# Long cross attentions: keys and values projected by fp32 matmuls from two context buffers instead of split fp32r matmuls

## The edit

The high and low parts of context and weights are gone, with the instructions of GpSimd and VectorE that make them. Keys (both stages) and values (cross3) are projected by fp32 matmuls straight from the loaded context and the loaded weights: two matmuls per chunk of keys instead of six, two per tile of 128 values instead of six. The context has two buffers and a semaphore for each; the loads of batches 0 and 1 are issued at the start of a stage, and that of batch b (2 or more) once TensorE has projected all of batch b - 2.

```diff
@@ -787,34 +787,31 @@
             def __init__(self, order, slot, loads, biased, shared):
                 self.order, self.slot, self.loads, self.biased, self.shared = order, slot, loads, biased, shared
                 self.nj = H // 2
...
+                self.loaded = (load0, load1)
                 W = self.WIDE
 
                 self.VG = HG * self.VH + (HD - 1 if shared else 0)
                 self.VW = 2 * self.VG
-                nw = K2 if shared else 2 * K2
                 ends = []
-                self.ctx, self.st = carve((K2, W), (64,), ends=ends)
+                ctx0, self.st = carve((K2, W), (64,), ends=ends)
                 assert ends[0] <= ROUNDED_AT, ends
                 ends = []
-                (xlo, xhi, self.stacks, self.q_low, qhi, qlo, whi, wlo,
-                 self.halves) = carve(
-                    (K2, W), (K2, W), (4, W), (4, 4 * S), (4, N), (4, N), (nw, D), (nw, D), (2 * 2 * HD,),
-                    memory=rounded, ends=ends)
+                (self.stacks, self.q_low, qhi, qlo, self.halves) = carve(
+                    (4, W), (4, 4 * S), (4, N), (4, N), (2 * 2 * HD,), memory=rounded, ends=ends)
                 self.q_all = hT_rounded[:, :].rearrange("p (a n) -> p a n", a=4)
-                self.xT = {"hi": xhi, "lo": xlo}
                 self.q = {"hi": qhi, "lo": qlo}
-                self.w = {"hi": whi, "lo": wlo}
-                self.v = carve((KT * self.VW + HD,), (KT * self.VW + HD,), start=ROUNDED_AT + ends[0])
+                *self.v, ctx1 = carve((KT * self.VW + HD,), (KT * self.VW + HD,), (K2, W), start=ROUNDED_AT + ends[0])
+                self.ctx = (ctx0, ctx1)
                 self.heads = []
                 for v in self.v:
                     groups = v[:, 0:KT * self.VW].rearrange("p (t g w) -> p t g w", t=KT, g=K2)
@@ -847,11 +844,10 @@
 
             def pe_k(self, pe, b, m, c, into):
                 a, w = self.span(c, "k")
-                pe.wait_ge(self.x_lo, 4 * self.U(b) + c + 1)
-                for n, (i, x_) in enumerate(THREE):
-                    for k in range(K2):
-                        ins = pe.matmul(bank(into, w), self.w[i][:, k, m * P:(m + 1) * P], self.xT[x_][:, k, a:a + w],
-                                        start=(n == 0 and k == 0), stop=(n == 2 and k == K2 - 1))
+                pe.wait_ge(self.loaded[b % 2], 32 * (self.U(b) // 2) + 32)
+                for k in range(K2):
+                    ins = pe.matmul(bank(into, w), wp[self.slot][:, 1, k, m * P:(m + 1) * P],
+                                    self.ctx[b % 2][:, k, a:a + w], start=(k == 0), stop=(k == K2 - 1))
                 ins.then_inc(self.k_psum, 1)
 
             def nv(self, b):
@@ -872,13 +868,13 @@
                                             start=True, stop=True)
                     ins.then_inc(self.v_psum, 1)
                     return
+                pe.wait_ge(self.loaded[b % 2], 32 * (self.U(b) // 2) + 32)
                 for kt in range(2 * i, min(2 * i + 2, KT)):
                     n = self.TILES[kt]
-                    for q, (x_, j) in enumerate(THREE):
-                        for k in range(K2):
-                            ins = pe.matmul(ps[0:n, into, (kt % 2) * D:(kt % 2 + 1) * D],
-                                            self.xT[x_][:, k, kt * P:kt * P + n], self.w[j][:, K2 + k, :],
-                                            start=(q == 0 and k == 0), stop=(q == 2 and k == K2 - 1))
+                    for k in range(K2):
+                        ins = pe.matmul(ps[0:n, into, (kt % 2) * D:(kt % 2 + 1) * D],
+                                        self.ctx[b % 2][:, k, kt * P:kt * P + n], wp[self.slot][:, 2, k, :],
+                                        start=(k == 0), stop=(k == K2 - 1))
                 ins.then_inc(self.v_psum, 1)
 
             def pe_scores(self, pe, b, j, which):
@@ -955,7 +951,6 @@
                                             W[:, 0, k, quad * 64:(quad + 1) * 64], hT[:, k, :],
                                             start=(k == 0), stop=(k == K2 - 1))
                     ins.then_inc(self.q_psum, 1)
-                pe.wait_ge(self.w_ready, self.order + 1)
                 for c in range(4):
                     self.pe_k(pe, 0, 0, c, 4 + c)
                 for i in range(3 if self.shared else 4):
@@ -1010,20 +1005,15 @@
             def sp(self, sp, s, ctxT):
                 sp.wait_ge(stage_done, s)
                 for b in range(B):
-                    if self.U(b):
-                        sp.wait_ge(self.x_lo, 4 * self.U(b))
+                    if b >= 2:
+                        sp.wait_ge(self.k_psum, 8 * self.U(b - 1))
+                        if not self.shared:
+                            sp.wait_ge(self.v_psum, self.nv(b - 1))
                     for k in range(K2):
-                        sp.dma_start(self.ctx[:, k, :], ctxT[b, k * P:(k + 1) * P, :]).then_inc(self.loaded, 16)
-
-
-            def pool_x(self, pool, b):
-                pool.wait_ge(self.loaded, 32 * self.U(b) + 32)
-                for c in range(4):
-                    if b:
-                        pool.wait_ge(self.k_psum, 8 * self.U(b - 1) + 4 + c + 1)
-                    a, w = self.span(c, "k")
-                    pool.tensor_copy(self.xT["hi"][:, :, a:a + w], self.ctx[:, :, a:a + w]).then_inc(self.x_hi, 1)
+                        sp.dma_start(self.ctx[b % 2][:, k, :], ctxT[b, k * P:(k + 1) * P, :])\
+                            .then_inc(self.loaded[b % 2], 16)
+
 
             def pool_q(self, pool, b, m):
                 if b:
@@ -1051,16 +1041,8 @@
                 pool.drain().then_inc(self.v_ones, 1)
                 if self.shared:
                     pool.tensor_copy(self.halves, const("fold")).then_inc(self.halves_ready, 1)
-                pool.wait_ge(wp_loaded[self.slot], 64 * self.loads)
-                kv = wp[self.slot][:, 1:2 if self.shared else 3, :, :].rearrange("p a k n -> p (a k) n")
-                pool.tensor_copy(self.w["hi"], kv)
-                pool.drain()
-                pool.tensor_tensor(self.w["lo"], kv, own(self.w["hi"]), ALU.subtract).then_inc(self.w_ready, 1)
-                self.pool_x(pool, 0)
                 pool.wait_ge(self.q_ready, 4 * self.order + 4)
                 for b in range(B):
-                    if b:
-                        self.pool_x(pool, b)
                     for m in range(K2):
                         self.pool_q(pool, b, m)
 
@@ -1148,12 +1130,6 @@
 
-            def dve_x(self, dve, b, c):
-                a, w = self.span(c, "k")
-                dve.wait_ge(self.x_hi, 4 * self.U(b) + c + 1)
-                dve.tensor_tensor(self.xT["lo"][:, :, a:a + w], self.ctx[:, :, a:a + w],
-                                  own(self.xT["hi"])[:, :, a:a + w], ALU.subtract).then_inc(self.x_lo, 1)
-
             def dve_k(self, dve, b, m, c, at):
                 a, w = self.span(c, "k")
                 dve.wait_ge(self.k_hi, 8 * self.U(b) + 4 * m + c + 1)
@@ -1192,8 +1168,6 @@
 
             def dve(self, dve, s):
                 dve.wait_ge(stage_done, s)
-                for c in range(4):
-                    self.dve_x(dve, 0, c)
                 for quad in range(4):
                     dve.wait_ge(self.q_psum, 4 * self.order + quad + 1)
                     qf = self.acc
@@ -1215,8 +1189,6 @@
                         self.dve_max(dve, J)
                         if j == 1 and b:
                             self.dve_rows(dve, b - 1)
-                        if 1 <= j <= 4 and b + 1 < B:
-                            self.dve_x(dve, b + 1, j - 1)
                         if b or j:
                             for c in (2, 3):
                                 self.dve_turn(dve, J - 1, c)
```

More of the change, by code:

```diff
@@ L789, in __init__ @@
                 self.nj = H // 2
-                names = ("weights_split", "q_psum", "q_split", "q_blocks", "ctx_loaded", "x_high", "x_low", "k_psum",
+                names = ("q_psum", "q_split", "q_blocks", "ctx_loaded0", "ctx_loaded1", "k_psum",
                          "k_high", "k_low", "v_psum", "v_kept", "s_psum", "max_ready", "exp_done", "pT_psum",
@@ L795, in __init__ @@
                     XSEM.update({n: sem("cross_" + n) for n in names})
-                (self.w_ready, self.q_psum, self.q_ready, self.qbd_ready, self.loaded, self.x_hi, self.x_lo,
+                (self.q_psum, self.q_ready, self.qbd_ready, load0, load1,
                  self.k_psum, self.k_hi, self.k_lo, self.v_psum, self.v_kept, self.s_psum, self.max_ready,
```

## What the kernel has to compute

```python
K = _split(k @ Wk.T + bk)        # k = v = ctx_1024: (8, 1601, 256)
V = _split(v @ Wv.T + bv)        # layer 2: Q, K and V use one matrix Wq, no biases, so K == V
scores = einsum('bhqd,bhkd->bhqk', Q, K) / sqrt(16)
out = einsum('bhqk,bhkd->bhqd', softmax(scores), V) @ Wo.T
```

## The kernel as it stood

| | |
|---|---|
| Median of 3 runs | 3131.7 us (3127.3 to 3136.28) |
| Profiled execution, its own time | 3135.72 us |
| Its span | 3133.9 us |
| cross2, from the stage's first matmul | 1539.9 to about 2040 us of the span |
| cross3, from the stage's first matmul | about 2296 to 2830 us of the span |
| 1700 to 1760 us (in cross2): busy PE, DVE, ACT, POOL | 55.74, 43.32, 38.56, 9.70 us; granted clock 1.00 |
| 2550 to 2600 us (in cross3): busy PE, DVE, ACT, POOL | 45.41, 34.03, 30.98, 9.10 us; granted clock 1.00 |
| L853, key projection | 768 matmuls, 188.0 us busy |
| L879, value projection of cross3 | 624 matmuls recorded |

### Its profile

The page is one execution under the profiler, slowest core; times in us unless marked ns, Lnnn a source line. Parts: engine busy times, 40 slices in busy tenths (PEclk is TensorE's granted clock), DMA queues, the critical chain, the costliest instruction groups (busy, mean ns, idle before and its releaser), DMA issues.

```text
span 3133.9 us, 49446 instructions
## 1 busy us (share of the span) xinstructions
PE 2530.9 (81%) x20314; PEld 2012.7 (64%) x20314; DVE 1838.2 (59%) x3455; ACT 1204.9 (38%) x1974; POOL 433.7 (14%) x307
## 2 busy tenths in 40 slices
PE   6999999372728278769889999779979999974799
PEld 4888887241414147458677777659967777762698
DVE  6656552727282827457667676447656666643665
ACT  3333331212111122232266666434336666643243
POOL 1212210404040400110121111010021111100000
PEclk9999999676768679879999999879989999985899
DMA  3001000200101001023101000012211000001221
GB/s 109 22 22 43 22 28 1 72 19 27 42 4 46 0 30 61 21 75 101 42 23 44 23 26 20 24 59 81 68 43 43 23 23 27 18 2 60 81 81 34
DMA packets 74791, 124.50 MB, mean 40 GB/s; under 512 B 5797, under 2 KB 56263, under 8 KB 74568
## 3 DMA queue, kind: packets, MB, share of 16 engines
q1 hardware_dynamic: 74568, 121.34, 11.5%
HBM read 120.80 MB, written 0.52 MB: 39 GB/s over the span
## 4 chain that ended last, share of the span: by engine, by line
PE 57%; issue 16%; DVE 16%; ACT 6%; DVEq 2%; POOL 1%; DMA 0%; POOLq 0%; SPq 0%; ACTq 0%
PE ps L910 7%; PE ps L1407 6%; PE ps L381 5%; PE ps L1384 4%; PE ps L928 4%; PE ps L391 4%; ACT w L1112 3%; PE ps L853 3%; DVE scratch L1839 3%; PE ps L895 3%; PE ps L237 2%; DVE scratch L1842 2%; PE ps L879 2%; PE ps L896 2%; PE ps L245 2%
## 5 line engine op out<-in xcount | busy, mean ns | idle before, releaser
L381 PE MATMUL ps<-rounded 128*128 128x512 f32 x1416 | 336.5, 396 | 17.9 <-DVEq L497 12.4
L910 PE MATMUL ps<-consts,w 128*128 128x128 f32 (+1 forms) x1664 | 275.0, 279 | 78.0 <-DVE w L1183 40.0
L381 PEld LDWEIGHTS ps<-rounded 128*128 128x128 f32 x1416 | 267.2, 191 | 78.5 <-DVEq L497 12.5
L1175 DVE TENSOR_REDUCE scratch<-ps 128x1 f32<-128x512 f32 (+1 forms) x512 | 262.7, 569 | 49.4 <-PE ps L896 43.9
L391 PE MATMUL ps<-rounded 128*128 128x256 f32 x2232 | 276.0, 284 | 11.6 <-DVE rounded L560 8.3
L391 PEld LDWEIGHTS ps<-rounded 128*128 128x128 f32 x2232 | 272.0, 192 | 18.9 <-DVE rounded L560 10.1
L910 PEld LDWEIGHTS ps<-consts,w 128*128 128x128 f32 (+1 forms) x1664 | 197.3, 141 | 134.1 <-issue 67.1
L1112 ACT ACTIVATE w<-ps 128x512 f32<-128x512 f32 x256 | 152.9, 597 | 321.1 <-PE ps L910 321.1
L1183 DVE COPY w<-ps 128x512 f32<-128x512 f32 (+1 forms) x256 | 125.2, 489 | 236.1 <-PE ps L910 235.0
L1117 ACT ACTIVATE w<-ps,scratch 128x512 f32<-128x512 f32 (+1 forms) x384 | 255.5, 706 | 9.4 <-DVE scratch L1177 6.3
L430 ACT ACTIVATE hn<-ps,cols 128x512 f32<-128x512 f32 x154 | 106.0, 689 | 265.9 <-PE ps L381 263.7
(11 more groups left out here) (307 smaller groups left out, 4502.3 us busy)
## 6 DMA issues: line engine op xcount, KB each, us to landing
scratch<-in_ctxT SPq DMA_DIRECT2D x32, 801.0 KB, 5.2
w<-in_w_l SPq DMA_DIRECT2D x34, 512.0 KB, 4.4
w<-in_w_l SPq DMA_DIRECT2D x17, 1024.0 KB, 7.9
scratch<-in_ctx SPq DMA_DIRECT2D x24, 512.0 KB, 5.1
w<-in_w_l SPq DMA_DIRECT2D x27, 256.0 KB, 3.0
w<-in_fc_w SPq DMA_DIRECT2D x8, 512.0 KB, 4.5
w<-in_mproj_w SPq DMA_DIRECT2D x4, 1024.0 KB, 8.2
w<-in_gate_l SPq DMA_DIRECT2D x8, 512.0 KB, 4.2
```

What stands on the lines that cost most here:

```text
L381: ins = pe.matmul(bank(bk), w[ii][:, k, m * P:(m + 1) * P], self.hT[jj][:, k, :], start=(n == 0 and k == 0), stop=(n == 2 and k == K2 - 1))
L910: ins = pe.transpose(ps[0:n, 4, i * P:(i + 1) * P], self.p[J % 2][:, kt * P:kt * P + n], ident)
L1175: dve.tensor_reduce(part[:, c:c + 1], bank(c, self.WIDTHS[c]), AX.X, ALU.max)
```

## Expected

The prediction took the chain of waits to run almost wholly through TensorE, with the projections on it. Projections +33 us, subtraction -5 and stage starts -14.5 gave about +14 us: 3146 us, range 3124 to 3161.

## Timing with the edit

Change in run time: +0.47%.

The changed kernel takes 3144.44 us (median of 8 runs, 3143.86 to 3153.21) where the kernel before took 3131.49 us (median of 8, 3126.36 to 3137.13): 1.0047 times as long, 95% interval 1.0034 to 1.0061, so 13 us or 0.47% slower. The predicted time was 3146 us. Two of the eight runs of the changed kernel took 3152.55 and 3153.21 us, the other six 3145.50 us or less.

What follows compares the result with a forecast made beforehand.

Steps and rivals of the forecast that it cites:

- The price of an fp32 matmul: TensorE projections: a chunk of keys 1.41 to about 1.72 us, a pair of value tiles 1.42 to about 1.74 us.
- How much of it lies on the path: Steps of cross2 and cross3: 68 key chunks +21 us, about 35 value pairs +11, the rest +1; sum +33 us.
- the chunk beside VectorE's work at a batch's end: Steps at a batch's end: some 14 of about 90 full key chunks are hidden there and cost nothing.
- those beside a wait for ScalarE: Steps with a wait for ScalarE: 8 of about 90 full key chunks are hidden there and cost nothing.
- The starts of the stages: Stage starts: keys no longer wait for the split, -6.5 us in cross2 and about -8 us in cross3.
- the -5 us for the steps: Each batch's second step: the 1.13 us low-part subtraction leaves the chain, TensorE's chunk takes over; 0.34 us x 14 counted.
- The forecast of the other side: Whole kernel: PE's extra 0.3 us mostly hidden, VectorE's 1.13 us won fully, some 22 us won, 3110 us; faster 0.17.

## Looking back

### Why the prediction was right

The forecast was 3146 us, slower by 14 us, and the kernel takes 3144.44 us, slower by 13 us (0.47%). The main cause is the one forecast: TensorE itself takes longer for the projections, and it sets the pace of nearly every step. In the chain of waits a 512-column chunk of keys went from 1.41 us (six fp32r matmuls) to 1.72 us (two fp32 matmuls, four records), and a pair of value tiles from 1.42 to 1.73 us. Fewer instructions, but more time.

- **The price of an fp32 matmul** was read from the feed-forward part of the same trace, where fp32 records followed each other every 0.43 us at 512 columns and every 0.22 us at 256. That gave 1.72 us for a chunk and 1.74 us for a pair; 1.72 and 1.73 were measured.
- **How much of it lies on the path** was forecast as +33 us: 68 full chunks and about 35 pairs, with the chunk beside VectorE's work at a batch's end and those beside a wait for ScalarE hidden. The chain of the kernel before does hold 68 full chunks and 35 pairs. With the fp32 matmuls alone, the split still made and waited for, the two stages grew by 31.5 us. A batch of cross2 went from 55.42 to 56.95 us, which is five times 0.31 (five of six full chunks). A batch of cross3 went from 59.57 to 62.73 us: nine times 0.31 (four chunks, five pairs), and 0.4 us in its first step, where ScalarE's work ends last before and after and covers a chunk and a pair.
- **The starts of the stages** were forecast to win 6.5 and 8 us, because keys need no split first. From the stage's first matmul to the first score it is now 25.0 us instead of 31.3 in cross2 and 26.7 instead of 34.6 in cross3.
- **The one term that was off** is the -5 us for the steps, from the subtraction that leaves VectorE's chain at each batch's second step. It came to nothing. The chain holds it in 13 steps (14 were counted). With the split taken out of the steps and fp32r kept, a batch does win 0.36 us, about 5 us in all; with fp32 the chunk in that step adds 1.91 us to the chain behind the small row matmuls, not 1.72, and the step is as long as before (3.80 us from the row matmuls to the last transposes, 3.84 us before by way of VectorE). Putting the split back into the changed kernel left its batches at 56.95 us. That whole step of the sum was 5 us too hopeful.
- **The forecast of the other side** (3110 us, the extra time hidden behind ScalarE and VectorE, and the 1.13 us won in full) needed slack on TensorE that is not there: halving the contraction took 4.6 us off a batch of cross2, near the 5.2 that its six shorter chunks add up to. Only in the first step of a batch of cross3 was the other side right: ScalarE's work, about 4 us in a row, ends last there in both kernels, and the forecast had counted those chunks as hidden.

The stages' own sum is +31.5 - 13.2 = +18.3 us, the medians differ by 13 us, and the forecast was +14. A part of the closeness of the total is luck. Earlier parts of the kernel, which the change does not touch, differ by up to 8 us between executions with the granted clock, and the traced stages hold such differences too: the last batch of cross2 took 57.00 us in the kernel before, where the granted clock was 0.66 and 0.69 on average in two windows of 5 us, and 53.69 us in the changed kernel, where it stayed at 1.00. By the stages the forecast was 4 us low, and without the clock differences in the last batches, by estimate (about +34 for the fp32 matmuls, -13 for the split), some 7 us low: 5 us the term above, the rest starts that won a little less in the stages' sums (13.2 us where 14.5 were forecast) and a price a little higher.

The Trainium skill (FP8 and Floating Point Precision, section TensorE Precision Notes) says that a true fp32 matmul takes four passes through the array. The trace agrees in the main: an fp32 matmul of 512 columns adds 0.86 us and an fp32r one 0.235 us, 3.7 times as long. So three products by fp32r are cheaper than one by fp32, by 18%, as long as the making of their parts is off the path.

### What to carry to other kernels

Before a split into several cheaper matmuls is replaced by one exact matmul, compare their times on TensorE per tile, by records of both forms in the same trace, and not by the number of instructions. Work taken from engines that are not on the path pays only where it was waited for, here at the start of each stage; in the steps a long TensorE operation takes over at once. Where the projections decide, the starts (no split before the first keys) and the steps (three fp32r products) want opposite choices; a kernel with fp32 at the starts and fp32r in the steps was not run.

### What the runs showed that was not expected

- A 512-column fp32r matmul adds 0.235 us to the chain (1.41 us for six), while each of the two records of an fp32 matmul adds 0.43 us, that is 0.215 us for half a record, at the same granted clock of 1.00. By the four passes that the Trainium skill names (FP8 and Floating Point Precision, section TensorE Precision Notes), with an fp32r matmul taken as one, the fp32 chunk would be an estimated four thirds of the fp32r one, 1.88 us; it is 1.72 us. Why fp32r keeps the slower pace was not tried.
- The same chunk of four records behind the small row matmuls adds 1.91 us instead of 1.72, and the six fp32r matmuls there 1.60 instead of 1.41: 0.19 us in either form.
- A stretch of untouched work took 107.2 to 107.3 us in four of the five profiled executions and 102.13 us in the fifth, with the granted clock at 1.00 (2.4 GHz) instead of 0.50 (1.2 GHz) near its end, though TensorE had stood idle for some 56 us before its last matmuls in the fifth execution as in the one of the kernel before. Such a difference is as large as what many changes are worth, so stages are to be compared, not only totals.
